# Local attention layers: bank-wise waits for maxima, last maxima ahead of the sums of squares, back projection in two halves

## The edit

It has three parts, all in the local layers.

- The values of a slot wait for all maxima taken but the last two reductions (`- 2`): those of the last pair lie in the S0 banks. The scores' wait is as it was.
- On VectorE, in slot `i == 2`, the maxima of the third and fourth pair stand ahead of the tile's sums of squares instead of behind them.
- On TensorE, in slot `i == 0`, the eight transposes of the first tile and the four matmuls of the back projection are interleaved: four transposes of Q, two matmuls, four transposes of K, two matmuls. Before, all eight transposes came first.

```diff
@@ -1094,7 +1094,7 @@
                     if n >= 1:
                         pe.wait_ge(S["oT_sb"], n)
                     if maxima_taken(g - 1):
-                        pe.wait_ge(S["max_sb"], 2 * maxima_taken(g - 1))
+                        pe.wait_ge(S["max_sb"], 2 * maxima_taken(g - 1) - 2)
                     for w in range(2 * TILES):
                         j, half = divmod(w, 2)
                         vals = v[u % V_RING] if half else v_even[u % 2]
@@ -1173,10 +1173,11 @@
                         pe.matmul(ps[:, bank, :], hT[u % 2][:, P * i:P * i + P], w_qkv[u // BATCH][:, INNER * part:INNER * part + INNER],
                                   start=True, stop=True).then_inc(S["v_ps" if bank == V else "qk_ps"], 1)
 
-                def turn_tile(n, g):
+                def turn_tile(n, g, parts=TWO):
 
                     pe.wait_ge(S["nrm_sb"], 2 * (n + 1))
-                    for part, (bank, freed) in enumerate(((Q, "QT_sb"), (K, "KT_sb"))):
+                    for part in parts:
+                        bank, freed = ((Q, "QT_sb"), (K, "KT_sb"))[part]
                         pe.wait_ge(S["rot_sb"], min(2 * g + 1 + part, 2 * CELLS))
                         if n >= 1:
                             pe.wait_ge(S[freed], n)
@@ -1184,6 +1185,19 @@
                             at = INNER * part + P * c
                             last = pe.transpose(ps[:, bank, P * c:P * c + P], W[n % W_RING][:, at:at + P], ident[:])
                         last.then_inc(S["tr_ps"], 1)
+
+                def project_back(u, half):
+
+                    if half == 0:
+                        pe.wait_ge(S["oT_sb"], CHUNKS * u + 2)
+                        if u >= 1:
+                            pe.wait_ge(S["u_sb"], 3 * u)
+                    else:
+                        pe.wait_ge(S["oT_sb"], CHUNKS * (u + 1))
+                    for c in (2 * half, 2 * half + 1):
+                        last = pe.matmul(ps[:, T, :], w_o[u // BATCH][:, c, :], oT[u % 2][:, c, :], start=c == 0, stop=c == CHUNKS - 1)
+                    if half:
+                        last.then_inc(S["wo_ps"], 1)
 
                 def maxima_of_pair(n, first):
 
@@ -1228,8 +1242,16 @@
                         pe.wait_ge(S["gl_sb"], 3 * (tail + 1))
                         pe.matmul(ps[:, T, :], w1[l][:, 0:P], hn[:], start=True, stop=True).then_inc(S["a_ps"], 1)
 
-                    if turned is not None and i < 2:
-                        turn_tile(TILES * turned + 2 * i, g)
+                    if turned is not None and i == 0:
+                        turn_tile(TILES * turned, g, (0,))
+                    if tail is not None and i == 0:
+                        project_back(tail, 0)
+                    if turned is not None and i == 0:
+                        turn_tile(TILES * turned, g, (1,))
+                    if tail is not None and i == 0:
+                        project_back(tail, 1)
+                    if turned is not None and i == 1:
+                        turn_tile(TILES * turned + 2, g)
                     if turned is not None and i == 2:
                         if before is not None:
                             pe.wait_ge(S["oT_sb"], before + 1)
@@ -1238,13 +1260,6 @@
                             pe.wait_ge(S["E_sb"], 2 * (pair + 1))
                         maxima_of_pair(CHUNKS * turned + 1, S0)
 
-                    if tail is not None and i == 0:
-                        pe.wait_ge(S["oT_sb"], CHUNKS * (tail + 1))
-                        if tail >= 1:
-                            pe.wait_ge(S["u_sb"], 3 * tail)
-                        for c in range(CHUNKS):
-                            last = pe.matmul(ps[:, T, :], w_o[l][:, c, :], oT[tail % 2][:, c, :], start=c == 0, stop=c == CHUNKS - 1)
-                        last.then_inc(S["wo_ps"], 1)
                     if tail is not None and i == 1:
                         pe.wait_ge(S["sq2_sb"], tail + 1)
                         pe.wait_ge(S["v_sb"], v_done)
@@ -1446,13 +1461,13 @@
                     if tail is not None and i == 3:
                         gated(tail, 0, T)
                         gated(tail, 1, V)
+                    if turned is not None and i == 2:
+                        maximum(CHUNKS * turned + 2, X0)
+                        maximum(CHUNKS * turned + 3, S0)
                     if n is not None:
                         squares(n)
                     if turned is not None and i < 2:
                         keep_keys(TILES * turned + 2 * i + 1)
-                    if turned is not None and i == 2:
-                        maximum(CHUNKS * turned + 2, X0)
-                        maximum(CHUNKS * turned + 3, S0)
                     if tail is not None and i == 1:
 
                         dve.wait_ge(S["rs_sb"], tail + 1)
```

## The program it belongs to

```python
h = shift_token(x)
q, k, v = split(h @ wqkv, 3)                # 8 heads of 64
q = l2norm(q) * qs; k = l2norm(k) * ksc
q, k = rotary_xpos(q, k)
# windows of 64 queries, each sees its own window and the one before it
sim = einsum('bhwid,bhwjd->bhwij', bq * 8.0, bk); sim = where(mask, -big, sim)
o = softmax(sim) @ bv
x = x + o @ wo                              # the back projection
h = layernorm(shift_token(x)) * lg + lb
a, g = split(h @ w1 + b1, 2)
x = x + (a * gelu(g)) @ w2 + b2
```

## Baseline

| what | value |
|---|---|
| median of 3 runs | 1455.16 us (1453.36 to 1457.03) |
| the profiled execution's own time | 1457.6 us |
| its span | 1456.0 us |
| TensorE matmul (PE) busy | 1202.5 us, 83% |
| VectorE (DVE) busy | 923.1 us, 63% |
| ScalarE (ACT) busy | 677.7 us, 47% |
| GpSimd (POOL) busy | 589.7 us, 40% |
| mean granted TensorE clock | 0.928 |

### One profiled run, no edit

How to read it: one execution, slowest core, us unless ns; L and a number is a source line. 1 busy time by engine, 2 the same in 40 slices (tenths; PEclk the granted TensorE clock), 3 DMA queues, 4 the chain that set the end, 5 groups by cost and what they waited for, 6 DMA issues and landing times. The chain is left out here.

```text
span 1456.0 us, 37893 instructions
## 1 busy us (share of the span) xinstructions
PE 1202.5 (83%) x15917; PEld 644.4 (44%) x15917; DVE 923.1 (63%) x1480; ACT 677.7 (47%) x1054; POOL 589.7 (40%) x659
## 2 busy tenths in 40 slices
PE   4347999999999884477999999999999999999851
PEld 2113333333333331235655566555555565566511
DVE  7688797897866641375666665666566666665216
ACT  3324666656654552133544554455445554554320
POOL 4664537446443202164554345434543354333000
PEclk9677999999999998688999999999999999999985
DMA  1441424336245111311111011101110111101013
GB/s 49 109 100 25 109 52 112 85 65 130 57 83 117 30 26 66 87 46 30 42 49 49 9 42 49 49 15 36 49 49 18 33 49 49 27 17 42 24 66 116
DMA packets 64371, 82.23 MB, mean 56 GB/s; under 512 B 9890, under 2 KB 48076, under 8 KB 63180
## 3 DMA queue, kind: packets, MB, share of 16 engines
q1 hardware_dynamic: 57712, 76.45, 21.2%
q10 hardware_dynamic: 6492, 3.38, 0.8%
HBM read 42.61 MB, written 22.02 MB: 44 GB/s over the span
## 5 line engine op out<-in xcount | busy, mean ns | idle before, releaser
L1512 POOL TENSOR_TENSOR b_W<-b_W,b_rot 128x512 f32<-128x512 f32 x128 | 160.4, 1274 | 339.4 <-DVE b_rot L1439 339.4
L578 DVE TENSOR_REDUCE a_mN<-a_ps 128x2 f32<-128x256 f32 (+3 forms) x256 | 202.4, 818 | 60.8 <-PE a_ps L378 60.4
L698 ACT ACTIVATE a_E<-a_ps 128x768 f32<-128x768 f32 (+1 forms) x192 | 168.8, 879 | 137.8 <-PE a_ps L404 135.2
L1173 PE MATMUL b_ps<-b_w_qkv,b_hT 128*128 128x512 f32 x384 | 191.0, 633 | 7.1 <-DMA b_hT<-xs 5.3
L418 PE MATMUL a_ps<-a_E,a_v 128*36 128x512 f32 (+3 forms) x1024 | 177.1, 446 | 18.7 <-DVE a_Ot L598 10.4
L1438 DVE TENSOR_TENSOR b_W<-b_ps,b_tab 128x512 f32<-128x512 f32 x128 | 87.8, 686 | 159.2 <-ACT b_sq L1315 159.2
L1307 ACT ACTIVATE b_E<-b_ps 128x512 f32<-128x512 f32 x128 | 69.4, 594 | 204.6 <-PE b_ps L1141 204.6
L1475 POOL TENSOR_TENSOR b_W<-b_W,b_rn 128x512 f32<-128x512 f32 x128 | 129.9, 1042 | 2.4
L372 PE MATMUL a_ps<-a_k,a_q 48*64 48x128 bf16 (+3 forms) x1024 | 78.7, 308 | 36.7 <-DVE a_mN L578 18.9
L1173 PEld LDWEIGHTS b_ps<-b_w_qkv,b_hT 128*128 128x128 f32 x384 | 71.5, 202 | 83.4 <-issue 67.4
L1136 PE MATMUL b_ps<-b_QT,b_KT 64*64 64x128 f32 (+1 forms) x2048 | 107.3, 297 | 0.0
(11 more groups left out here) (188 smaller groups left out, 2639.6 us busy)
## 6 DMA issues: line engine op xcount, KB each, us to landing
a_Pq<-kept_probs SPq DMA_DIRECT2D x128, 72.0 KB
b_v_even<-b_v SPq DMA_DIRECT2D x16, 520.0 KB, 5.1
b_v_even<-b_v SPq DMA_DIRECT2D x16, 390.0 KB, 6.0
split_rows<-a_s SPq DMA_DIRECT2D x16, 384.0 KB, 2.6
a_q<-split_rows SPq DMA_DIRECT2D x32, 192.0 KB, 4.6
a_k<-split_rows SPq DMA_DIRECT2D x32, 192.0 KB, 6.0
split_rows<-a_s SPq DMA_DIRECT2D x16, 256.0 KB, 2.1
b_xT<-xs SPq DMA_DIRECT2D x16, 256.0 KB, 2.8
```

Of the source, the lines that this page charges most:

```text
L578: dve.tensor_reduce(mN[G_ % 2][:, i, 2 * pp:2 * pp + 2], ps[:, first:first + 2, off:off + P * i + P], AX_X, ALU.max).then_inc(S["max_sb"], 1)
L698: act.activation(E[g % 2][:, :, CHUNK_OFF[c]:CHUNK_OFF[c] + n], ps[:, S0:S0 + 2, 0:n], ACT.Exp, scale=SCALE_A).then_inc(S["E_sb"], 1)
L1173: pe.matmul(ps[:, bank, :], hT[u % 2][:, P * i:P * i + P], w_qkv[u // BATCH][:, INNER * part:INNER * part + INNER], start=True, stop=True) ...
L1512: pool.tensor_tensor(w, w, r, ALU.add).then_inc(S["add_sb"], 1)
```

## Timing with the edit

Run time went down by 4.3%.

| what | before | after |
|---|---|---|
| median, 4 runs each | 1454.91 us | 1393.39 us |
| ratio | | 0.9573, 95% interval 0.9554 to 0.9592 |
| span of the profiled execution | 1456.0 us | 1391.9 us |
| TensorE matmul (PE) busy | 1202.5 us, 83% | 1179.3 us, 85% |
| mean granted TensorE clock | 0.928 | 0.941 |

What follows compares the result with a forecast made beforehand. TensorE was taken as the limit in the steady part of the local layers. Savings of 33 (wait) + 19 (clock) + 7 (K transposes) = 59 us off 1455 gave 1396 us, range 1384 to 1413 us.

Steps and rivals of the forecast that it cites:

- The wait for the maxima: Values matmuls, once per unit: start at about 917.3 instead of waiting for VectorE's last maximum; 2.2 us a unit, 33 us.
- The granted clock: Values and scores after the idle stretch: no fall to 0.50, 1.6 us a unit, 24 us, taken as 19 us.
- The reserve for time given back: Gated hidden layer behind the scores waits closely on VectorE, so part of the clock's 24 us may come back; 19 taken.
- The K transposes: First tile: half of the back projection fills their 0.52 us wait for VectorE's rotation; 7 us in 14 waits.
- How many units: Local layers: the values' wait counted in 15 units, the K transposes' wait in 14.
- a denser TensorE that is granted less clock: Strongest way to slower: half clock over one more 11 us slot per unit adds 80 us, near 1495 us; slower 0.02.
- The sums of squares: On VectorE, moved back by 2.5 us; ScalarE asks for them only two tiles later, so nothing waits on that.

## Afterwards

### Why the prediction was right, and where its terms were off

The forecast was 1396 us from three terms, 33 + 19 + 7 = 59 us; measured were 1393.39 us against 1454.91, 61.5 us less. The main cause is that TensorE, which sets the pace of the local layers, no longer stands idle for 2.5 us per unit before the values, and so is no longer put on half its clock for the work behind it. Both together are 3.7 of the 4.45 us that a unit lost (47.77 to 43.32 us); they alone, without the cut of the back projection, gave 1404.79 us.

**The wait for the maxima: forecast 2.2 us a unit; about 2.1 measured.** The forecast was that the values would start when their own banks' maxima end, and that the scores would then wait 0.3 us for the last ones. The recorded wait fell from 2.50 to 0.19 us. From the values' start to the exponentials behind the scores it then took 2.90 us, where it took 2.71 us at full clock with the idle time filled by other work, so that the scores waited for nothing: 0.19 us of waiting in the scores. 2.31 - 0.19 = 2.1 us.

**The granted clock: forecast 1.6 us a unit, cut to 1.3 for time given back; measured 1.6.** The forecast read the fall to 0.50 behind the idle time as its consequence. With the idle time filled by matmuls of no use, and the maxima ending where they did, the clock stayed at 1.00 and the unit fell from 47.77 to 46.17 us. So the mechanism was right; that its 1.6 us came out exactly was luck. It set 4.10 us for values and scores against 2.50 us in another slot, but that stretch of 2.50 us was cut short: it holds 99 matmuls where the 4.10 us hold 105, and in that slot the way from the first values matmul (884.92) to the exponentials (887.66) is 2.74 us. Values and scores lost only 1.28 us (3.99 against 2.71). The other 0.3 us was lost in the projection behind them, which began at a lowered clock, 0.89 over 2.80 us; the forecast had no term for it. The reserve for time given back in the gated hidden layer was wrong: from VectorE's first rotation product in slot `i == 3`, where that layer lies, to the one in slot `i == 0` it takes 11.37 us before and after. The Trainium skill, in "TensorE: Matmul & The Clock Gate", section "What's actually happening", says that the array's clock is gated by how busy it has been recently; by that rule a filled gap costs nothing and an empty one may cost more than itself, and the filled kernel agrees, with 14 us gained from added work.

**The K transposes: forecast 0.52 us a unit and 7 us; measured 0.74 us.** This term was mis-sized, as it was taken from the recorded wait alone. The rows list the four Q transposes as 0.63 us long. The work behind them now starts 0.46 us after their start, beside their end; the K transposes, which had to wait, started 1.15 us after it. That is 0.69 us instead of 0.52, and the K transposes then took 0.05 us less. In the whole change this part is worth about 11 us (1404.79 without it, 1393.39 with it).

**How many units: forecast 15, or 14 for the cut.** The profile shows 61.4 us, or 13.8 units of 4.45 us: twelve steady ones gave 53.4 us, the filling of the pipeline 6.9 us and its drain 1.1 us. With the measured sizes but the forecast's counts the sum would have been 15 x 3.7 + 14 x 0.74 = 66 us. So the sizes left out about 7 us and the counts put in about 4.5 us too much; that the total came within 2.5 us is in part luck.

**What would have made it slower**, a denser TensorE that is granted less clock, did not come: from 700 to 1300 us the mean granted clock went from 0.97 to 1.00. The price put on it, 80 us for a slot of 11 us at half clock in 15 units, was also low: the scores took 2.70 us at half clock and 1.60 us at full, and by that ratio a slot of 11 us would grow by over 7 us, more than 100 us in all (an estimate). **The sums of squares**, moved back by 2.5 us, held up nobody, as forecast: ScalarE waits for VectorE's sums in neither trace, and GpSimd waits for them 17.5 us in 13 waits in both.

The parts do not add. Moving VectorE's last maxima ahead of the sums of squares gave 33 us alone, letting the values wait only for the maxima in their own banks 34 us, cutting the back projection in two 17 us: 84 us in all against 61.5 together. Either part of the maxima alone brought back the clock in every steady unit and the cut alone in five of twelve, and that can be had once.

### What to carry to other kernels

Where TensorE sets the pace, price an idle stretch as the wait plus the slow work behind it: look at the granted clock in the stretches just after it, and follow it until the clock is back. Here a 2.5 us wait cost 4.1 us, of which 0.3 us lay behind the values and scores. To price the slow work, compare from one event to the same event, and not two stretches cut by eye. Before adding up parts of a change that were measured one at a time, look whether they share such a term.

A semaphore that counts several banks can be waited on by the user of one bank at that bank's count. Where both the order on the producer and the count are changed, each is worth about 1 us of wait here (2.50 us became 1.48 us with the order alone and 1.30 us with the count alone), and the clock comes with the first.

### What the runs showed of the hardware

The clock does not follow the length of the idle time alone. With only the back projection cut, the same 2.50 us wait after the same work was followed by clock 0.50 in seven steady units and by 1.00 in five; in the kernel before, whose units are 0.76 us longer than the seven, it fell in all twelve. Waits of 1.48 and 1.30 us were followed by 1.00 in every steady unit. Nor does the fall keep its place behind the idle time: in two long units in succession, with the cut alone, the way from the values' start to the exponentials took 4.29 and then 3.77 us, and from there to VectorE's first rotation product 1.73 and then 2.29 us. That the unit's length decides how the idle time falls against the time at which the chip judges it would fit the alternation, and the section of the Trainium skill named above calls the window free-running; no run here varied the unit's length alone, and only one execution of each kernel was traced, so this stays a reading.

The clock differs in the drain of the pipeline as well. The last unit's output came 25.95 us after the one before it, and 27.75 us in the changed kernel. First the stretch of the kernel before, then that of the changed one:

```profile
1380.00:1406.00 26.00, 17.81 (x66) 6.49 (x64) 5.38 (x9) 7.02 (x9) 1.22 (x2) 0.93 0.03 11
```

```profile
1314.00:1342.00 28.00, 20.40 (x67) 7.53 (x66) 5.34 (x8) 7.02 (x9) 1.22 (x2) 0.82 0.03 10
```

The cut of the back projection acts here too: its first half no longer waits for the last turned values and starts 0.50 us after the transposes ahead of it, where the back projection started 1.34 us after them. From its start to the last output it took 25.13 us instead of 22.49, at a mean clock of 0.82 instead of 0.93, and the busy times of VectorE, ScalarE and GpSimd agree within 0.04 us. So 0.84 us were gained and 2.64 us lost. The same two matmuls, before and after:

```profile
1400.11 1.12 PE L1229 MATMUL b_ps<-b_hn,b_w 128*128 128x512 f32 x2 [0.77 <-ACT b_gl L1363]
```

```profile
1333.85 2.08 PE L1243 MATMUL b_ps<-b_hn,b_w 128*128 128x512 f32 x2 [0.77 <-ACT b_gl L1378]
```

With one part of the change alone that last stretch took 27.81 us (the order), 26.00 us (the eased wait) and 26.78 us (the cut). Each figure is from one traced execution, so whether they go with the kernel or with the execution is not shown.
